# The order of GpSimd's work in a beat: layer scaling before or after the norm's steps

**Profiler page.** How to read it: one execution, slowest core, us unless ns; L and a number is a source line. 1 busy time by engine, 2 the same in 40 slices (tenths; PEclk the granted TensorE clock), 3 DMA queues, 4 the chain that set the end, 5 groups by cost and what they waited for, 6 DMA issues and landing times. The chain is left out here.

```text
span 1446.9 us, 41344 instructions
## 1 busy us (share of the span) xinstructions
PE 1172.5 (81%) x13398; PEld 777.6 (54%) x13399; DVE 962.4 (67%) x2338; ACT 756.8 (52%) x1970; POOL 722.2 (50%) x844
## 2 busy tenths in 40 slices
PE   3982599989899998888878687787672999999964
PEld 1552244444444444555555454555451999999963
DVE  4996888898988855555656556768755344444425
ACT  1221554555554525666666555566542677777740
POOL 3000387877777880111255545355765456555540
PEclk9996699999999999989999988999855899999985
DMA  3001000000000004111111111122211122222228
GB/s 128 0 0 38 11 0 1 0 0 0 0 0 0 0 1 129 41 25 37 37 40 41 48 32 53 28 61 58 92 42 51 53 68 67 66 68 68 66 85 306
DMA packets 67555, 66.63 MB, mean 46 GB/s; under 512 B 13135, under 2 KB 57167, under 8 KB 67175
## 3 DMA queue, kind: packets, MB, share of 16 engines
q1 hardware_dynamic: 56679, 43.14, 11.0%
q0 software_dynamic: 8448, 17.58, 3.8%
q10 hardware_dynamic: 2304, 4.20, 0.8%
HBM read 29.93 MB, written 23.00 MB: 37 GB/s over the span
## 5 line engine op out<-in xcount | busy, mean ns | idle before, releaser
L2221 ACT ACTIVATE e_hT<-e_ph,e_b 128x128 f32<-128x128 f32 x544 | 155.4, 369 | 77.2 <-PE e_ph L2178 75.5
L1652 ACT ACTIVATE a_E<-a_E,a_nm 128x96 f32<-128x96 f32 x512 | 148.8, 363 | 85.1 <-DVE a_nm L1842 84.8
L474 POOL TENSOR_TENSOR s_pc<-s_wide,VP 128x512 f32<-128x512 f32 x112 | 143.2, 1279 | 61.2 <-ACT s_wide L553 55.2
L707 PE MATMUL s_pbc<-s_AT,s_sel 120*128 120x512 bf16 x400 | 134.4, 386 | 31.5 <-ACT s_wide L553 16.8
L465 POOL TENSOR_TENSOR s_acc<-s_acc,s_pb 128x512 f32<-128x512 f32 x112 | 142.4, 1272 | 21.9 <-DVE s_pb L636 21.4
L2189 PE MATMUL e_py<-e_shared,e_hT 128*128 x1088 | 151.8, 283 | 1.4 <-ACT e_hT L2221 0.8
L718 PE MATMUL s_pout<-s_pa,s_opT 128*128 128x512 f32 x288 | 151.6, 608 | 0.0
L2178 PE MATMUL e_ph<-e_xT,e_w1s 128*128 128x128 f32 x1088 | 148.3, 280 | 0.4 <-DVE e_w1s L2250 0.3
L1359 POOL DMA_INDIRECT slots<-m_pay,m_pos x128 | 127.4, 996 | 41.8 <-issue 41.0
L2159 POOL DMA_INDIRECT picks<-e_yw,e_rows x136 | 135.7, 998 | 22.5 <-POOL e_tick L2157 20.9
L2189 PEld LDWEIGHTS e_py<-e_shared,e_hT 128*128 128x128 f32 x1088 | 132.9, 193 | 5.4 <-issue 3.3
(11 more groups left out here) (271 smaller groups left out, 2426.2 us busy)
## 6 DMA issues: line engine op xcount, KB each, us to landing
a_V<-a_VT SPq DMA_DIRECT2D x176, 68.0 KB, 2.3
e_rows<-slots SPq DMA_DIRECT2D x136, 66.0 KB, 1.8
c_y<-picks SPq DMA_DIRECT2D x16, 512.0 KB, 6.0
X<-in_x SPq DMA_DIRECT2D x8, 512.0 KB, 8.6
out<-c_o ACTq DMA_DIRECT2D x16, 256.0 KB, 5.5
picks<-e_yw,e_rows POOLq DMA_INDIRECT x136, 2.3
e_w<-in_w SPq DMA_DIRECT2D x1, 2048.0 KB, 8.0
slots<-m_pay,m_pos POOLq DMA_INDIRECT x128
```

The costliest lines, as they stand in the source:

```text
L474: nc.gpsimd.tensor_tensor(prod_c[k][:].rearrange("p (a b) -> p a b", a=HALF), wide[k][:].rearrange("p (a b) -> p a b", a=HALF), window(n, ...
L707: pe.matmul(p_bc[bank_of["spread", t]][:], sel[:, t % 5, :], AT[j][:, t // 5, :], start=True, stop=True).then_inc(bc, 1)
L1652: act.activation(E[t % 2][:, o, :], E[t % 2][:, o, :], ACT.Exp, bias=nm[:, t % 2, o:o + 1]).then_inc(powered, 1)
L2221: ins = act.activation(hT[j % 2][:, q, :], p_h[j % 2][:, q * P:(q + 1) * P], ACT.Gelu, bias=b1[:, bass.ds(e, 1), q:q + 1].rearrange("p o h ...
```

**Old kernel.**

| what | value |
|---|---|
| time, median of 3 runs | 1444.69 us (1444.68 to 1453.74) |
| the profiled execution: time, span | 1448.74 us, 1446.9 us |
| TensorE matmul busy, share of span | 1172.5 us, 81% |
| VectorE busy | 962.4 us, 67% |
| ScalarE busy | 756.8 us, 52% |
| GpSimd busy | 722.2 us, 50% |
| from 610 to 960 us: TensorE, VectorE, ScalarE, GpSimd busy | 278.4, 216.2, 217.8, 142.2 us of 350 |
| granted TensorE clock there | 0.91 of full |

**Computes.**

```python
# 8192 tokens of 128 channels; attention over a window of 65 keys, 8 heads
xn  = layernorm(x)                                  # the "norm" below
res = local_rel_attention(xn, Wq, Wk, Wv, Wo, rel_bias)
xs  = layer_norm(xn + res)                          # ln1: first scaling, tile xs
res = relu(xs @ W_lin + b_lin)                      # the layer's product
xs  = layer_norm(xs + res)                          # ln2: last multiplication, tile z
x   = x + xs
# then routing of every token to 2 of 8 experts, and the experts
```

**Change tried.** Within GpSimd's loop over the beats, the two blocks of the layer (scaling `xs`, last multiplication `z`) move in front of the two blocks of the norm (multiplication of `XA`, square `nsq`). The waits of each block move with it; the number of instructions, their sizes and all other engines' programs stay. The transfers stood behind all four and still do.

```diff
                 for t in range(BEATS):
-                    h = spread_at(t - 1)
-                    if h is not None:
-                        pool.wait_ge(n_rooted, h + 1)
-                        nc.gpsimd.tensor_tensor(tokens(h), tokens(h), nsq[:], ALU.mult).then_inc(n_normed, 1)
-                    h = centred_at(t)
-                    if h is not None:
-                        pool.wait_ge(n_copied, h - FIRST + 1)
-                        pool.wait_ge(n_normed, h)
-                        nc.gpsimd.tensor_tensor(nsq[:], tokens(h), tokens(h), ALU.mult).then_inc(n_squared, 1)
                     h = at(t, LIN)
                     if h is not None and h < LATE:
                         pool.wait_ge(inverted1, h * 2 + 2)
...
                         nc.gpsimd.tensor_tensor(z[:], c2g[:], sq2[:], ALU.mult).then_inc(scaled2, 1)
+                    h = spread_at(t - 1)
+                    if h is not None:
+                        pool.wait_ge(n_rooted, h + 1)
+                        nc.gpsimd.tensor_tensor(tokens(h), tokens(h), nsq[:], ALU.mult).then_inc(n_normed, 1)
+                    h = centred_at(t)
+                    if h is not None:
+                        pool.wait_ge(n_copied, h - FIRST + 1)
+                        pool.wait_ge(n_normed, h)
+                        nc.gpsimd.tensor_tensor(nsq[:], tokens(h), tokens(h), ALU.mult).then_inc(n_squared, 1)
                     for part in range(1, 4):
                         g = group_at(t - part, WRITE)
                         if g is not None and part < SHARES[g]:
                             send(g, part)
```

**Estimate beforehand.** No engine was taken to be full: in the 350 us of overlapping beats each waits for another in turn. From 1444.7 us, 33 us for the wait and 3 us for the last multiplication gave 1409 us, range 1397 to 1423.

**Outcome.** The kernel now needs 3.1% less time.

| | before | after |
|---|---|---|
| time, median | 1444.68 us (4 runs, 1434.35 to 1453.74) | 1399.37 us (4 runs, 1397.11 to 1400.4) |
| span of the profiled execution | 1446.9 us | 1395.3 us |

The ratio is 0.9686, with a 95% interval of 0.962 to 0.9753: 3.1% faster, 45 us by the medians.

A forecast was written before the change was run, and what follows sets the result against it.

The forecast's parts named there:

- The wait: In eleven beats TensorE's layer product waits about 3.2 us for GpSimd's scaling; the scaling put first saves 33 us.
- The clock: TensorE, idle less, may also keep its clock, 0.91 of full before: a little more gain, no number given.
- The last multiplication: Layer's last multiplication before the norm's: VectorE's closing add waited 7.7 us for it in seven beats; 3 us counted.
- The way to slower: Norm's multiplication, 1.26 us later in 13 beats, delays the next key product: 1461 us; slower by over 1%, chance 0.02.

**Why the direction was right and the time in the range, and which terms were not.**

**The main cause.** In eleven beats TensorE stood idle for about 3.2 us, 35.5 us in all, because GpSimd's scaling was queued behind a square that waits for the centring of another chunk, and the matmuls right behind the idle time ran slowly, which cost 18.8 us more in the trace. With the scaling in front the wait is 1.8 us in these beats, the matmuls behind it are fast, and the kernel takes 1399.4 us instead of 1444.7 us. The scaling moved alone gave 1407.2 us beside 1447.8 us; the last multiplication moved alone gave 1448.2 us beside 1447.8 us, that is no gain; and with the new order kept, but TensorE made to wait for the square as well, its wait was 23.1 us and the kernel took 1433.9 us beside 1401.7 us. So it is the product's wait for the scaling, not GpSimd's order as such.

**The wait, 33 us in the prediction.** The prediction counted 3 us in each of eleven beats for TensorE's wait for the scaling. This step held: the stretch from the centring to the layer's product shrank by 35.2 us over the eleven beats (46.8 to 11.6 us). The reasoning is worth copying: ScalarE and VectorE waited for TensorE in these beats, and TensorE waited for a scaling whose last input was ready 0.9 to 1.9 us before the centring began, so most of the wait reached the end.

**The clock, "a little more" in the prediction.** This is the term that was mis-sized. The prediction said that TensorE, idle less, might also keep its clock, gave that no number in the sum, and so put it at nothing. It was worth 18.8 us by the trace: behind the idle wait the matmuls of the beat ran slowly, the product for instance in 2.08 us and not in 1.02 us, and the stretch from it to the next transpose of the attention's output shrank from 57.5 to 38.8 us. That idleness is the reason was shown by filling it: three more matmuls inside each wait, with the wait for GpSimd unchanged, made the kernel faster, 1435.1 us beside 1447.8 us; the stretch behind the wait fell from 57.5 to 41.1 us, and the granted clock between 610 and 960 us went from 0.91 to 0.97. The two levels are those of 1.2 and 2.4 GHz; 2.08 against 1.02 us for the same matmuls is a factor of two. The trace of the kernel before held the hint: the product took 1.12 us in some of the beats and 2.08 us in others.

**The last multiplication, 3 us in the prediction.** This step failed: GpSimd's last multiplication of the layer, moved in front of the norm's, was to bring 3 us of VectorE's waits for it. VectorE did lose these waits, 7.7 us, but moved alone the multiplication made no difference (ratio 1.0014, 0.9985 to 1.0042). What the traces show beside it is a loss in VectorE's routing work. GpSimd's two multiplications now run beside more of its small operations: a cast of 128x16 that took 0.17 us alone took 1.04 us beside them, and this cast, the comparisons and the sum of masks behind it together took 11.1 us in four beats instead of 7.1 us. The attention's scores on VectorE follow them without a gap, and TensorE's waits for these scores rose by 3.7 us, from 30.2 to 33.9 us, which agrees with a loss of some 4 us that reaches TensorE. It is near to the 4.4 us by which the two stretches, from the centring to the layer's product and from there to the transpose, shrank more (35.2 + 18.8 = 54.0 us) than the whole part from the first of these centrings to the last attention scores (49.6 us). But that sum does not prove it: in a second profiled execution of the change, set against the same trace of the kernel before, 8.6 us are missing and these routing operations are only 4.4 us longer. Nor is the loss tied to the last multiplication alone: with only the scaling moved, the same operations took 7.4 us in one profiled execution and 10.4 us in another. Whether the last multiplication adds a few us once the scaling is early stays open: the full change and the scaling alone were 1401.7 and 1405.9 us on one chip, with overlapping intervals.

**The way to slower.** The prediction's rival was that the norm's multiplication, now behind the layer's last one, would hold up the next beat's key product and bring the time to 1461 us. VectorE's wait for that product fell instead, from 64.6 to 15.2 us between 600 and 960 us, and neither the key product nor the square, which is read two beats later, shows a wait for GpSimd in the profile after.

**The total.** 36 us were forecast and 45 us measured, and 1399.4 us lies inside the range of 1397 to 1423 us, 2.4 us from its fast end. One large term was right, a second was left without a number, and the small one was wrong. That the time stayed in the range with a term of 18.8 us left out is partly luck: 4.4 us were lost again elsewhere, and the 3 us for the last multiplication, which no run showed as a gain, made up for a part of the term.

**What to carry to other kernels.**

In an engine's program, put the work whose inputs are ready before the work that waits for something of the same step, above all where another engine waits for the former in that step; look for an idle time whose releaser itself waited for something that the waiting engine doesn't need. When such a wait is on TensorE, look at the durations of the matmuls right behind it and add what they lose to the gain. And when an engine starts earlier, check what the engine beside it does at that time.

**What the runs showed of the hardware.**

- Behind idle waits of 2.1 to 3.4 us TensorE's matmuls ran at half rate in some beats and not in others: the same product took 2.08 us in some beats and 1.12 us in others behind waits of 3.21 us, and with TensorE made to wait for the square it took 2.04 us once behind a wait of 2.08 us and 1.10 us in most of the other beats. What decides between the beats is not settled by these runs.
- A small operation of VectorE can take several times its own time beside a GpSimd multiplication: a cast took 1.04 us beside it and 0.17 us alone, two small comparisons that make the routing masks 1.37 and 0.36 us. The Trainium skill, page "SBUF — State Buffer", section "Who interferes with whom", says that VectorE and GpSimd share a pair of ports, that a VectorE operation with two inputs in SBUF contends there with a GpSimd operation that reads SBUF, and that a VectorE operation in a 2-port mode, which a cast can enter, and GpSimd block each other. The trace agrees in that the small operations end with GpSimd's or up to 0.2 us later: the cast at 700.18 us beside a multiplication that ended at 700.15 us, the comparisons at 701.58 us beside one that ended at 701.37 us. That this cast ran in such a mode no run shows. With the scaling alone in front, where GpSimd's multiplication started only after the last of the three routing operations (cast, comparisons, sum of masks) had begun, two of the four beats in one profiled execution showed all of them short (0.17, 0.36 and 0.23 us).
